# New opening of a graph attention kernel: own scores by matmuls, and the core's rows in two halves

### What is the reference?

```python
h = jnp.maximum(layernorm(x), 0.0)            # x: (8192, 256)
hw = h @ W                                    # W: (256, 256)
s1, s2 = hw @ attn[:256, 0], hw @ attn[256:, 0]
e = leaky_relu(s1[:, None] + s2[None, :], negative_slope=0.2)
e = jnp.where(adj > 0, e, -9e15)              # adj: (8192, 8192) int32
out = x + elu(softmax(e, axis=1) @ hw)
```

### What was edited?

- The 16 own dots of VectorE become matmuls: the own rows are centred by VectorE, transposed by TensorE, copied out by ScalarE (`centred_T`, in the room of the output rows), and multiplied with two columns, W times each attention vector.
- The own rows' factors are made, spread and copied in two halves of four row tiles. The first four node tiles are weighed and summed for the first half of the rows, and then for the second; their masks are made in halves too.
- VectorE measures all eight own tiles, ScalarE none. ScalarE's sums of the second group's first three tiles move into the loop.
- The score matrix is loaded between the two halves of the own x, the first two adjacency tiles singly ahead of the next x.
- TensorE's filler matmuls go from 12, 14, 8 to 20, 4, 5.
- Branch hints move from near the end to the middle of each engine's loop.

The diff, cut to its core; of the functions that are replaced, the removed lines stand in the kernel above.

```diff
-BY_ACT = (2, 5) + (4,) * (GROUPS - 2)
+BY_ACT = (0, 5) + (4,) * (GROUPS - 2)
 ACT_OUTS = 4
-NORM_STEPS = 2
+FIRST_NORM_STEPS, NORM_STEPS = 1, 2
 PACK_STEPS = 3
-WARM_FIRST, WARM_SECOND, WARM_THIRD = 12, 14, 8
+WARM_FIRST, WARM_SECOND, WARM_THIRD = 20, 4, 5
+HALF = OWN // 2
+HALF_ROWS = ROWS // 2
...
+        centred_T = out_rows.rearrange("p k (c n) -> p k c n", c=KC)
+        wa_col = sb("wa_col", [PART, KC, 2], FP32)
...
-        ps_r = [acc[0], acc[OWN // 2]]
-        ps_wa = [acc[2][:, 0:F], acc[3][:, 0:F]]
+        ps_r = [acc[0], acc[HALF]]
+        ps_wa_col = acc[1][:, 0:2 * KC]
+        ps_wa = acc[3][:, 0:F]
+        ps_T = [acc[HALF + i].rearrange("p (k c n) -> p k c n", k=2, c=KC) for i in range(OWN // 2)]
+        ps_own = [acc[2 + 3 * p][:, 0:2 * HALF].rearrange("p (k a) -> p k a", a=2) for p in range(2)]
...
-        ACT_MEASURED_IN = (((), (3,), (4,), (), (), (), (), ()),) \
+        ACT_MEASURED_IN = (((0, 1, 2), (3,), (4,), (), (), (), (), ()),) \
             + (((0,), (1,), (2,), (3,), (), (), (), ()),) * (GROUPS - 1)
-        MEASURED_IN = (((), (), (5,), (6, 7), (), (), (), ()),) \
+        MEASURED_IN = (((), (5,), (6,), (7,), (), (), (), ()),) \
             + (((4,), (5,), (6,), (7,), (), (), (), ()),) * (GROUPS - 1)
-        OWN_DOTTED_BEFORE, OWN_DOTTED_AT = (4, 5), (6, 7)
-        SCORED_AT, PACK_AT = 1, 2
         CENTRED_IN = ((), (), (), (0, 1), (2, 3), (4, 5), (6, 7), ())
         DOTTED_IN = ((), (), (), (), (0, 1), (2, 3), (4, 5), (6, 7))
...
                 sync.dma_start(x_own[:, 2 * i:2 * i + 2, :], x_dram[0][:, 2 * i:2 * i + 2, :]).then_inc(x_first[i], 16)
-            sync.dma_start(score_sb[:, :], score_dram).then_inc(attn_loaded, 16)
+                if i == 1:
+                    sync.dma_start(score_sb[:, :], score_dram).then_inc(attn_loaded, 16)
+            for k in range(PAIR):
+                sync.dma_start(adj_ring[:, 0, k, :], adj_dram[0][:, k, :]).then_inc(adj_first[k], 16)
             load_x(1)
-            load_adj(0)
+            load_adj(1)
             sync.dma_start(w_sb[:, :, :], w_dram).then_inc(w_loaded, 16)
             per_group = GROUP // PAIR
-            for m in range(1, PAIRS):
+            for m in range(2, PAIRS):
+                if m == PAIRS // 2:
+                    hinted = sync.mark_branch_hint_location()
                 load_adj(m)
                 if m % per_group == 1 and 2 <= m // per_group + 1 < GROUPS:
                     load_x(m // per_group + 1)
-            hinted = sync.mark_branch_hint_location()
             for t in range(OWN):
                 if t == OWN - 1:
...
+            def make_half_mask(j, half):
+                rows = slice(half * HALF_ROWS, (half + 1) * HALF_ROWS)
+                if half == 0 and j < PAIR:
+                    act.wait_ge(adj_first[j], 16)
+                elif half == 0 and j == PAIR:
+                    act.wait_ge(adj_loaded[1], 16)
+                nc.scalar.activation(mask[:, j, rows], adj_ring[:, j // PAIR, j % PAIR, rows], ACT.Relu,
+                                     scale=EDGE).then_inc(mask_ready if half else mask_half_ready, 1)
...
+            def keep_wa_col():
+                act.wait_ge(wa_col_done, 1)
+                nc.scalar.activation(wa_col.rearrange("p c a -> p (c a)"), ps_wa_col, ACT.Copy).then_inc(wa_col_ready, 1)
+            def keep_wa():
+                act.wait_ge(wa_done, 1)
+                nc.scalar.activation(wa_bc[:, :], ps_wa, ACT.Copy).then_inc(wa_ready, 1)
+            def keep_centred_T(i):
+                act.wait_ge(centred_T_done, i + 1)
+                nc.scalar.activation(centred_T[:, 2 * i:2 * i + 2, :, :], ps_T[i], ACT.Copy).then_inc(centred_T_ready, 1)
+            def exp_r(p):
+                act.wait_ge(s1_ready, p + 1)
+                nc.scalar.activation(r_own[:, tiles_of(p)], s1_own[:, tiles_of(p)], ACT.Exp, bias=ln_weight[:, 0:1],
+                                     scale=SLOPE - 1.0).then_inc(r_exp_ready, 1)
             def keep_r(half):
+                rows = slice(half * HALF_ROWS, (half + 1) * HALF_ROWS)
                 act.wait_ge(r_spread, half + 1)
                 nc.scalar.activation(r_bc[:, rows], ps_r[half][:, :], ACT.Copy).then_inc(r_ready, 1)
+            keep_wa_col()
+            keep_centred_T(0)
+            keep_centred_T(1)
+            make_half_mask(0, 0)
             act.wait_ge(const_ready, 6)
+            exp_r(0)
             exps(0)
+            keep_wa()
+            value_high(0, 0)
             keep_r(0)
+            make_half_mask(1, 0)
+            value_high(0, 1)
+            keep_centred_T(2)
+            make_half_mask(2, 0)
+            value_high(0, 2)
+            keep_centred_T(3)
+            make_half_mask(3, 0)
+            value_high(0, 3)
+            make_half_mask(0, 1)
+            exp_r(1)
+            exps(1)
+            make_half_mask(1, 1)
             keep_r(1)
+            make_half_mask(2, 1)
+            make_half_mask(3, 1)
             for g in range(GROUPS):
                 n = g + 1
+                if g == GROUPS // 2:
+                    hinted = act.mark_branch_hint_location()
                 for k in range(GROUP):
                     j = g * GROUP + k
                     if n < GROUPS:
                         for i in ACT_MEASURED_IN[g][k]:
                             mean_by_act(n, i)
                     for i in HIGHS_IN[k]:
+                        if g > 0 or i >= HALF:
                             value_high(g, i)
                     if n < GROUPS:
                         for i in ACT_MEASURED_IN[g][k]:
...
+            def centre(k):
+                if k % 2 == 0:
+                    dve.wait_ge(mean_ready, k // 2 + 1)
+                nc.vector.tensor_scalar(centred[:, 0, k, :], x_own[:, k, :], neg_mean[:, k:k + 1], 0.0, ALU.add,
+                                        ALU.max).then_inc(centred_ready, 1)
+            def norm_own(p):
+                dve.wait_ge(aggregated, 2 * p + 2)
+                nc.vector.tensor_scalar(var_eps[:, tiles_of(p)], mean_var[:, tiles_of(p), 1], LN_EPS, None, ALU.add) \
+                    .then_inc(chain_step, 1)
...
+            def finish_own(p):
+                dve.wait_ge(own_dotted, p + 1)
+                dve.wait_ge(rstd_ready, p + 1)
+                nc.vector.tensor_tensor(s1_own[:, tiles_of(p)], ps_own[p][:, :, 0], rstd[:, tiles_of(p)], ALU.mult) \
+                    .then_inc(s1_ready, 1)
+                nc.vector.tensor_tensor(s2_all[:, tiles_of(p)], ps_own[p][:, :, 1], rstd[:, tiles_of(p)], ALU.mult) \
+                    .then_inc(s2_ready, 1)
+            def cut_r(p):
+                dve.wait_ge(r_exp_ready, p + 1)
+                cut(r_high[:, tiles_of(p)], r_own[:, tiles_of(p)]).then_inc(r_high_ready, 1)
+            def word_r(p):
+                dve.wait_ge(r_high_ready, p + 1)
+                nc.vector.tensor_copy(high_half(r_word[:, tiles_of(p)]), r_high[:, tiles_of(p)]).then_inc(r_word_ready, 1)
+                nc.vector.tensor_tensor(rest_half(r_word[:, tiles_of(p)]), r_own[:, tiles_of(p)], r_high[:, tiles_of(p)],
+                                        ALU.subtract).then_inc(r_word_ready, 1)
...
+                dve.wait_ge(mask_half_ready if ready is first_half_ready else mask_ready, j + 1)
                 if j >= WORD_RING:
                     dve.wait_ge(word_used, j - WORD_RING + 1)
...
+            def weigh_half(j, half):
+                weigh(j, slice(half * HALF_ROWS, (half + 1) * HALF_ROWS), word_ready if half else first_half_ready)
+            def own_means(i):
+                measure(0, 2 * i)
+                measure(0, 2 * i + 1)
+                means(2 * i, 2 * i + 2, i)
+            own_means(0)
+            centre(0)
+            centre(1)
+            own_means(1)
+            norm_own(0)
+            centre(2)
+            centre(3)
+            own_means(2)
+            centre(4)
+            centre(5)
+            finish_own(0)
+            measure(0, 6)
+            cut_r(0)
+            measure(0, 7)
+            word_r(0)
             pack(0)
+            means(6, 8, 3)
+            centre(6)
+            centre(7)
+            norm_own(1)
+            dve.wait_ge(r_ready, 1)
+            weigh_half(0, 0)
+            value_rest(0, 0)
+            weigh_half(1, 0)
+            value_rest(0, 1)
+            weigh_half(2, 0)
+            value_rest(0, 2)
+            finish_own(1)
+            weigh_half(3, 0)
+            cut_r(1)
+            value_rest(0, 3)
+            word_r(1)
+            pack(1)
+            dve.wait_ge(r_ready, 2)
+            for k in range(HALF):
+                weigh_half(k, 1)
...
                 more = n < GROUPS
+                if g == GROUPS // 2:
+                    hinted = dve.mark_branch_hint_location()
                 for k in range(GROUP):
                     if more and k == GROUP - 1:
                         last_scores(n)
-                    if g == 0 and k == 0:
```

(175 more changed lines are left out.)

64 lines of the change are left out of this document (6 added, 58 removed).

### What did one profiled run look like?

How to read it: one execution, slowest core, us unless ns; L and a number is a source line. 1 busy time by engine, 2 the same in 40 slices (tenths; PEclk the granted TensorE clock), 3 DMA queues, 4 the chain that set the end, 5 groups by cost and what they waited for, 6 DMA issues and landing times.

```text
span 208.5 us, 4578 instructions; the slowest of 8 cores (206.5 to 208.5 us)
## 1 busy us (share of the span) xinstructions
PE 194.2 (93%) x1670; PEld 170.5 (82%) x1670; DVE 162.5 (78%) x474; ACT 157.4 (75%) x364; POOL 15.2 (7%) x18
## 2 busy tenths in 40 slices
PE   8198999999999999999999999999999999999940
PEld 8088888888888888888888888888888888888820
DVE  0658999999999999999999999879976660144450
ACT  2859999999999999999999999999592000144430
POOL 1020003003000300300030030003000000000000
PEclk9759999999999999999999999999999999999995
DMA  5999999999999899989998999976000000001110
GB/s 141 306 333 347 305 313 341 321 319 335 346 308 292 300 255 294 299 283 322 313 289 240 314 291 292 251 236 204 0 0 3 2 0 3 0 32 47 53 62 22
DMA packets 7658, 43.86 MB, mean 210 GB/s; under 512 B 848, under 2 KB 1872, under 8 KB 2640
## 3 DMA queue, kind: packets, MB, share of 16 engines
q1 hardware_dynamic: 7632, 43.52, 66.9%
HBM read 42.47 MB, written 1.05 MB: 209 GB/s over the span
## 4 chain that ended last, share of the span: by engine, by line
PE 89%; DMA 4%; ACT 2%; DVE 1%; SPq 1%; issue 0%; DVEq 0%
PE acc L933 27%; PE acc L930 27%; PE acc L931 27%; DMA score_sb<-w_columns_attn 4%; PE acc L965 4%; PE acc L902 2%; PE acc L956 1%; PE acc L894 1%; SPq L348 1%; ACT act_out L429 1%; ACT act_out L423 1%; PE acc L912 1%; DVE mean_T L774 0%; DVE out_rows_sb L784 0%; DVE x_plus L778 0%
## 5 line engine op out<-in xcount | busy, mean ns | idle before, releaser
L933 PE MATMUL acc<-arena 128*128 128x257 f16 x512 | 139.5, 275 | 0.0
L931 PE MATMUL acc<-arena 128*128 128x257 f16 x512 | 139.0, 272 | 0.0
L930 PE MATMUL acc<-arena 128*128 128x257 f16 x512 | 138.7, 272 | 0.0
L681 DVE SCALAR_TENSOR_TENSOR arena<-r_bc,u_word,arena 128x1024 f32<-128x1024 f32 (+1 forms) x65 | 82.1, 1263 | 8.8 <-PE acc L933 8.7
L411 ACT ACTIVATE arena<-arena 128x1024 bf16<-128x1024 int32 x64 | 66.5, 1042 | 0.0
L931 PEld LDWEIGHTS acc<-arena 128*128 128x128 f16 x512 | 49.6, 97 | 8.2
L930 PEld LDWEIGHTS acc<-arena 128*128 128x128 f16 x512 | 50.4, 99 | 6.4
L933 PEld LDWEIGHTS acc<-arena 128*128 128x128 f16 x512 | 49.7, 97 | 6.5
L460 ACT ACTIVATE arena<-arena,value_scale 128x256 f16<-128x256 f32 x64 | 30.2, 494 | 0.1
L669 DVE SCALAR_TENSOR_TENSOR arena<-arena,value_scale 128x256 f16<-128x256 f32 x64 | 29.6, 473 | 0.0
L621 DVE SCALAR_TENSOR_TENSOR dot_out<-arena,wa_bc 128x256 bf16<-128x256 f32 x72 | 27.0, 417 | 3.2 <-ACT wa_bc L465 2.7
(11 more groups left out here) (61 smaller groups left out, 87.6 us busy)
## 6 DMA issues: line engine op xcount, KB each, us to landing
arena<-adj_columns SPq DMA_DIRECT2D x32, 1024.0 KB, 7.8
arena<-x_nodes SPq DMA_DIRECT2D x7, 1024.0 KB, 10.3
x_own<-x_nodes SPq DMA_DIRECT2D x4, 256.0 KB, 5.2
out_rows<-out_rows_sb SPq DMA_DIRECT2D x8, 128.0 KB, 2.0
score_sb<-w_columns_attn SPq DMA_DIRECT2D x1, 258.0 KB, 7.6
w_sb<-w_rows SPq DMA_DIRECT2D x1, 256.0 KB, 12.3
```

The source lines that it names most:

```text
L681: nc.vector.scalar_tensor_tensor(out=word[:, j % WORD_RING, rows], in0=r_bc[:, rows], scalar=u_word[:, j:j + 1], in1=mask[:, j % MASK_RING ...
L930: nc.tensor.matmul(sums, high, value_high, start=(j == 0), stop=False)
L931: last = nc.tensor.matmul(sums, rest, value_high, start=False, stop=False)
L933: last = nc.tensor.matmul(sums, high, value_rest, start=False, stop=(j == TILES - 1))
```

### What were the times without the change?

| What | Before |
| --- | --- |
| time, median of 3 (lowest to highest) | 209.99 us (209.8 to 210.2) |
| the profiled execution's own time, its span | 210.43 us, 208.5 us |
| TensorE busy, share of the span | 194.2 us (93%) |
| VectorE busy | 162.5 us (78%) |
| ScalarE busy | 157.4 us (75%) |
| granted clock, mean of core 0 | 0.969 |
| HBM | 42.47 MB read, 1.05 MB written |

### Faster or slower?

The edit cost 2.3% of the run time.

The changed kernel takes 215.19 us (213.45 to 215.22, 4 runs) against 210.0 us; the ratio is 1.0227, 95% interval 1.0175 to 1.0279. It is slower, on the side that was forecast, but by 5.2 us instead of 0.8, and outside the range.

What follows compares the result with a forecast made beforehand. TensorE's gapless stream sets the end; its earlier start is lost to work inside it and late ScalarE and VectorE, so tile 8 comes 1 to 2 us later, less some tenths for hints: 210.8 us, range 207.5 to 213.0.

Steps and rivals of the forecast that it cites:

- the side that was forecast: Whole kernel: slower than before, at 210.8 us; chances slower 0.53, within 0.2% 0.09, faster 0.38.
- the earlier start: Opening: TensorE's first stream matmul comes at about 16 us instead of 20.82, 4.5 to 5 us sooner.
- ScalarE's chain: ScalarE's work up to the second group's centring: about 25 us from near 8.5 us; centring ends at 38 to 39 us.
- What stands inside the stream: TensorE's stream: transposes, dots and the second spread now inside it take 2 to 3 us of the earlier start.
- the hand-overs: Hand-overs between engines ahead of the second group's centring: ScalarE idles some 5 us in them.
- the stall of TensorE at tile 4: TensorE's stream before tile 8: a stall at tile 4 on the way, no size given.
- The hints: Program end: the moved branch hints may give back some tenths of a us behind the last store.
- The rival: Hand-overs cost ScalarE only 1 us, tile 8 starts near 39 us, time 207 us; chance of faster 0.38.

### Why the prediction had the side right and the size too small

**The main cause.** The change made the kernel slower, 215.19 us against 210.0 us, because ScalarE's program reaches the value of tile 4 and the centring of the second group too late, and VectorE and TensorE wait for it. From the first matmul of the stream to VectorE's last instruction the median of the cores goes from 181.4 to 190.2 us, more than the 3.8 us of earlier start and the 3.2 us of shorter end give back. When three of ScalarE's five sums and squares of the second group were given to VectorE, and the second adjacency pair was loaded ahead of the second group's x, nothing else being changed, this distance was 186.0 us on every core and the kernel took 207.84 us. So 4.2 of the 8.8 us are shown to be ScalarE's lateness with what hangs on it; 2.6 are TensorE's own extra work, and 2.0 are not taken apart. Of the 7.4 us by which the total fell, only about half is the stream: on the slowest core of the profiled execution the first matmul also came at 17.2 instead of 21.0 us, which those two changes do not explain.

**That the earlier start is lost again: right.** The prediction said that the first matmul would come 4.5 to 5 us sooner, near 16 us, and that ScalarE's chain would eat this. The first matmul comes at 15.5 to 17.8 us on seven cores (19.1 to 20.8 before), and the chain more than eats it.

**What stands inside the stream: right.** 2 to 3 us were put down for transposes, dots and the second spread. On the slowest core the transposes take 0.44, the dots 1.71 and the spread 0.49 us of the stream, 2.6 us.

**ScalarE's chain: the step that failed, by its sizes.** The prediction added up a begin at 8.5 us, 25 us of work and some 5 us of idle time to a centring that ends at 38 to 39 us, and so had tile 8, the first of the second group, at 43 to 44 us, 1 to 2 us later than before. All three terms were too small. In the median of the cores ScalarE begins at 9.6 us, works 26.1 us and idles 6.1 us; the centring ends at 41.8 us and tile 8 starts near 47.1 us, some 5.5 us later than before. On the slowest core it begins at 10.0 and idles 8.9 us; the centring ends at 45.0 and tile 8 starts at 50.5 us. The 5 us were right for the hand-overs alone: with the second adjacency pair loaded ahead of the second group's x ScalarE idles 4.7 to 4.9 us on the six cores whose first matmul is not late. What was not seen is the wait for that pair, which the change put behind 1 MB of x in the queue: 1.7 to 3.1 us on seven cores. Its removal gained only 0.8 us in the median from first matmul to VectorE's end, because ScalarE then waits some 1.7 us for the second half's transposes and dots. On the slowest core the idle time has another cause, which follows.

**The slowest core: not in the sum.** The prediction took one opening for all cores. The path to the first matmul now runs through small matmuls on TensorE, at whatever clock is granted: on core 5 it is 0.55 from 10 to 20 us, the own dots of the first half take 3.41 instead of 1.90 us, and the first matmul comes at 20.99 us, no sooner than before. ScalarE, which waits for these matmuls, idles longer there. Three of four executions had such a core with a mean clock of 0.965 or 0.966 and a slowest span of 213.3 or 213.4 us; the fourth had none, a slowest span of 211.5 us, and took 213.45 us. So about 1.8 us of the loss hang on this core, and without it the time would still be outside the range. Why the clock falls on one core and not on another with the same gap (TensorE stood 1.67 us for the score matrix on core 5, and 1.80 us on core 0, which stayed at 1.00) is open: eight more filler matmuls kept the first matmul at 18.1 us or sooner on all cores of the profiled execution, but changed the end of the program too, and took 216.0 us.

**The clock behind the stall: not in the sum, and worth 0.9 us.** The prediction named the stall of TensorE at tile 4, but nothing that follows it. After 2.94 us of standing still the granted clock of the slowest core is 0.57 from 38 to 42 us, mostly the lower level, and tiles 4 to 7 take 12.3 us. They take 11.4 us on the two cores where the clock stays at 1.00 behind stalls of 2.37 and 2.63 us, and in the kernel with both changes, since their weights come late there too; so the lower clock costs 0.9 us of the 1.7 us above the 10.6 us of before. The length of the stall does not settle it: with only the pair loaded sooner, stalls of 2.93 to 2.94 us left the clock at 1.00 on two cores (188.7 us from first matmul to VectorE's end) and were followed by the lower one on others (189.2 to 189.6). The Trainium skill, "TensorE: Matmul & The Clock Gate", section "HAM oscillation — how this bites in real kernels", says that waits between bursts of matmuls bring the clock down again and that the next burst starts slow. The rows of six cores here agree; those of two do not show it.

**The hints: right in sign, far too small.** The prediction allowed some tenths. The hints alone, in the kernel before, took it to 207.42 us, ratio 0.9865 (0.9841 to 0.9889). The span's end behind VectorE's last instruction falls from a median of 5.8 to 2.7 us. It is luck that this error stood against the others: without the gain the forecast would have been too low by some 3 us more.

**The rival: its number came near by luck.** It said that if the hand-overs cost ScalarE only 1 us the time would be 207 us. No run shows hand-overs that short. With both changes the kernel takes 207.84 us, but ScalarE still idles 4.7 us, the stream still runs 186.0 instead of 181.4 us, and some 3 us of the time are the hints' gain.

### What carries over to other kernels?

When a stream starts earlier, add up the program of every engine that feeds it, from its first instruction to the first point where the stream was tight before, with its waits and loads in their new order; work that an engine did while the start was waited for has no free place any more. A stall of TensorE can cost more than its length: read the granted clock of the stretch behind it, on every core, and compare with cores on which the clock did not fall before you price it. And test a theory by an interval between two events of the trace on each core, not by the total alone, when the slowest core changes from execution to execution.

### What did the runs show of the hardware that was not expected?

- Where the branch hint stands matters for the end of the program: 5.5 to 6.3 us from VectorE's last instruction to the end of the span with late hints, 2.65 to 2.8 us with hints in mid-loop. The slowest core's instruction queues moved 15 and 11 packets before, and 13 and 8 with the hints moved. The Trainium skill, "Runtime: NRT & Kernel Launch", section "Instruction fetch mechanics", says that a taken branch to code that isn't loaded has to wait for its fetch. The packets fit this, but no row shows that the 3 us are such a fetch. The gain is not secure: with eight filler matmuls more, far ahead of the hint, four cores were back at 6.3 to 6.6 us, and on exactly these the second instruction queue moved 11 packets instead of 8, as before.
- The own dots are not small though they have only two moving columns: the eight float32 matmuls of a half (16 matmul records, 128 x 128 against two columns) took 1.90 us at full clock and 3.41 us mostly at the lower one.
- The same stall can leave the clock or lower it: of the eight cores of one execution, all with a stall of 2.93 to 2.97 us at tile 4, two kept a granted clock of 1.00 behind it.
